# 64 experts' gate and up: weights as moving operand, token-major product, transpose, and a joined accumulation

**Profiler page.** How to read it: one execution, slowest core, us unless ns; L and a number is a source line. 1 busy time by engine, 2 the same in 40 slices (tenths; PEclk the granted TensorE clock), 3 DMA queues, 4 the chain that set the end, 5 groups by cost and what they waited for, 6 DMA issues and landing times.

```text
span 2885.0 us, 61365 instructions
## 1 busy us (share of the span) xinstructions
PE 2683.8 (93%) x23589; PEld 2252.2 (78%) x23589; DVE 2253.3 (78%) x6197; ACT 1060.5 (37%) x1558; POOL 808.1 (28%) x830
## 2 busy tenths in 40 slices
PE   3799999999999999999999999999999999966998
PEld 2678888888888888888888888888888888735887
DVE  4478888888888888888888888888888888733555
ACT  3234344444444344434443344444444343221111
POOL 1000123222232232222322223222232232344344
PEclk9999999999999999999999999999999999967999
DMA  6276344444444434433444334444444432265776
GB/s 193 69 190 165 93 131 134 118 111 104 114 120 112 109 104 111 113 101 98 112 112 108 95 101 112 105 99 102 104 104 101 100 91 52 50 167 145 192 183 134
DMA packets 322215, 336.10 MB, mean 117 GB/s; under 512 B 46676, under 2 KB 302751, under 8 KB 321412
## 3 DMA queue, kind: packets, MB, share of 16 engines
q1 hardware_dynamic: 286404, 307.37, 41.1%
q0 software_dynamic: 33792, 18.52, 3.9%
q10 hardware_dynamic: 1728, 6.29, 0.7%
HBM read 191.65 MB, written 221.81 MB: 143 GB/s over the span
## 4 chain that ended last, share of the span: by engine, by line
PE 75%; DVE 15%; issue 3%; another core or an unknown queue 2%; ACT 1%; POOL 0%; DMA 0%; SPq 0%; DVEq 0%; POOLq 0%; ACTq 0%
PE mixp L1338 32%; PE attn_out L1274 6%; DVE nm L929 5%; PE first L1240 5%; PE second L1258 4%; DVE hid L1021 4%; PE mixp L1443 4%; PE misc L1211 3%; PE misc L1169 3%; PE misc L1374 2%; PE misc L1248 2%; PE second L1455 2%; PE misc L1223 2%; PE misc L1413 2%; PE misc L1285 2%
## 5 line engine op out<-in xcount | busy, mean ns | idle before, releaser
L640 POOL DMA_INDIRECT expert_slots<-row_mem,sidx x512 | 506.3, 989 | 1084.5 <-PE first L1240 773.5
L755 ACT ACTIVATE exps<-second 128x1024 f32<-128x1024 f32 x512 | 525.7, 1027 | 750.6 <-PE second L1258 732.8
L1338 PE MATMUL mixp<-w_h,r_part_h 128*128 128x256 f32 x3072 | 667.3, 298 | 10.9 <-DVE hid L1021 6.3
L929 DVE TENSOR_REDUCE nm<-first 128x4 f32<-128x1024 f32 x508 | 618.9, 1218 | 24.5 <-PE first L1240 21.1
L1338 PE MATMUL mixp<-w_h,r_part_l 128*128 128x256 f32 x3072 | 610.7, 280 | 0.0
L1338 PE MATMUL mixp<-w_l,r_part_h 128*128 128x256 f32 x3072 | 610.2, 280 | 0.0
L1338 PEld LDWEIGHTS mixp<-w_h,r_part_h 128*128 128x128 f32 x3072 | 468.7, 189 | 61.3 <-DVE hid L1021 22.4
L1338 PEld LDWEIGHTS mixp<-w_l,r_part_h 128*128 128x128 f32 x3072 | 469.6, 188 | 0.0
L1338 PEld LDWEIGHTS mixp<-w_h,r_part_l 128*128 128x128 f32 x3072 | 469.6, 188 | 0.0
L1021 DVE SCALAR_TENSOR_TENSOR x_mem<-mixp,C,x_mem 128x256 f32<-128x256 f32 x768 | 334.8, 478 | 69.9 <-PE mixp L1338 66.0
L1021 DVE SCALAR_TENSOR_TENSOR hid<-mixp,C,hid 128x256 f32<-128x256 f32 x704 | 301.6, 476 | 110.3 <-PE mixp L1338 110.2
(11 more groups left out here) (234 smaller groups left out, 3737.2 us busy)
## 6 DMA issues: line engine op xcount, KB each, us to landing
kst<-k_parts SPq DMA_DIRECT2D x256, 192.0 KB
qst<-q_parts SPq DMA_DIRECT2D x256, 192.0 KB
q_parts<-nat_h SPq DMA_DIRECT2D x128, 256.0 KB
k_parts<-ctx_part_h SPq DMA_DIRECT2D x64, 256.0 KB
k_parts<-nat_h SPq DMA_DIRECT2D x64, 256.0 KB
q_parts<-nat_l SPq DMA_DIRECT2D x64, 256.0 KB
exps<-in_wgu SPq DMA_DIRECT2D x30, 384.0 KB
expert_slots<-row_mem SPq DMA_DIRECT2D x16, 642.0 KB, 6.4
```

The lines of the kernel that those rows point to most:

```text
L640: pool.e.indirect_dma_start(out=slots_dram, out_offset=bass.IndirectOffsetOnAxis(ap=sidx[b % 2][:, t, k:k + 1], axis=0), in_=row[b % 2][:, ...
L755: act.e.activation(exps[:, j % NU, :, :, :].rearrange("p k t s -> p (k t s)"), second[:, :, :].rearrange("p k s -> p (k s)"), ACT.Exp, sca ...
L929: dve.e.tensor_reduce(nm[u % 2][:, :, 2 * j:2 * j + 2].rearrange("p t k -> p k t"), (mixp_mem if in_mixp(b, kind, j) else first)[:, :, :]. ...
L1338: m = pe.e.matmul(mixp[q % 2][:, t * D:(t + 1) * D], src[i][:, dt, t * P:(t + 1) * P], wmix[n][j][:, l, dt, :], start=(k == 0), stop=(k == ...
```

**Old kernel.**

| | before |
|---|---|
| median of 3 runs | 2884.8 us |
| profiled execution, its own time | 2886.73 us |
| span of its trace | 2885.0 us |
| TensorE matmul busy | 2683.8 us (93%) |
| VectorE busy | 2253.3 us (78%) |
| ScalarE busy | 1060.5 us (37%) |
| GpSimd busy | 808.1 us (28%) |
| mean granted TensorE clock | 0.981 |
| chain that ended last: PE, DVE, issue | 75%, 15%, 3% |

**Computes.**

```python
xb = x_buf[:E * C].reshape(E, C, -1)          # E = 64 experts, C = 128 rows, 256 columns
g = jnp.einsum('ecd,edf->ecf', xb, w_gate)    # f = 192
u = jnp.einsum('ecd,edf->ecf', xb, w_up)
h = jax.nn.silu(g) * u
y = jnp.einsum('ecf,efd->ecd', h, w_down).reshape(E * C, -1)
contrib = y[safe] * (flat_w * valid.astype(flat_w.dtype))[:, None]
routed = jax.ops.segment_sum(contrib, tok, num_segments=T)
return routed + shared
```

**Change tried.**

- Gate and up: instead of four products with weights as the stationary operand (96 columns each) and the 128 rows passing, the transposed rows stand and the 384 weight columns pass. The result is token-major (128 x 384 instead of 4 times 96 x 128).
- Silu and the product follow in that layout; the routing weight is multiplied in there (one three-operand instruction of VectorE), not after the down projection.
- A new piece `e_swap` transposes the product (two transposes of 128 x 96), and ScalarE copies it to SBUF.
- The sum over common rows is a third matmul into the same PSUM bank as the down projection, so VectorE's scale and add become one copy.
- The down projection is one turn later (`e - 3`), and the matrices of equal rows have four buffers instead of two; their reuse waits for the down projection of four experts before.

```diff
-    for e in range(NE + 2):
+    for e in range(NE + 3):
...
-        if e >= 2:
-            yield ("e_down", e - 2)
+        if 0 <= e - 2 < NE:
+            yield ("e_swap", e - 2)
+        if e >= 3:
+            yield ("e_down", e - 3)
...
+        htok = [xdT[:, i, 0:2 * FC] for i in range(2)]
-        same = [hid[:, i, 0:P] for i in range(2)]
+        same = [hid[:, i, k * P:(k + 1) * P] for k in range(2) for i in range(2)]
...
 scalar: e_gate
                     act.wait_ge(t_eg, e + 1)
+                    act.wait_ge(t_es, e - 1)
+                    act.wait_ge(t_dn, NB)
+                    act.e.activation(htok[e % 2], mixp[e % 2][:, 0:2 * FC], ACT.Silu).then_inc(a_silu, 1)
+                elif what == "e_swap":
+                    e, = a
+                    act.wait_ge(t_es, e + 1)
                     act.wait_ge(t_ed, e - 1)
                     act.wait_ge(t_dn, NB)
-                    v = mixp[e % 2][0:FC, :].rearrange("p (u f s) -> p u f s", u=2, f=2)
-                    act.e.activation(ehid[e % 2], v[:, 0], ACT.Silu).then_inc(a_silu, 1)
+                    act.e.copy(ehid[e % 2], bank1[1][0:FC, 0:2 * P].rearrange("p (f s) -> p f s", f=2)).then_inc(a_hT, 1)
 vector: e_same, e_gate, e_down
-                    dve.wait_ge(t_dup, e - 2)
+                    dve.wait_ge(t_ed, e - 3)
                     dve.wait_ge(t_ht, NB)
-                    dve.e.tensor_scalar(same[e % 2], attn_out[:, 0:P], low_no, None, ALU.is_equal).then_inc(v_same, 1)
+                    dve.e.tensor_scalar(same[e % 4], attn_out[:, 0:P], low_no, None, ALU.is_equal).then_inc(v_same, 1)
...
-                    dve.e.tensor_tensor(ehid[e % 2], ehid[e % 2], v[:, 1], ALU.mult).then_inc(v_eh, 1)
+                    dve.e.scalar_tensor_tensor(htok[e % 2], htok[e % 2], erow[e % NX][:, D + e:D + e + 1],
+                                               mixp[e % 2][:, 2 * FC:4 * FC], ALU.mult, ALU.mult).then_inc(v_eh, 1)
...
-                    if e:
-                        dve.e.tensor_scalar(ey[e % NY], y, w, None, ALU.mult).then_inc(*seq.up())
-                        dve.wait_ge(v_seq, seq.n)
-                        dve.wait_ge(t_dup, e)
-                        dve.e.tensor_tensor(ey[e % NY], ey[e % NY], bank1[1][:, 0:D], ALU.add).then_inc(v_ey, 1)
-                    else:
-                        dve.e.tensor_scalar(ey[e % NY], y, w, None, ALU.mult).then_inc(v_ey, 1)
+                    dve.e.tensor_copy(ey[e % NY], bank2[e % 2][:, 0:D]).then_inc(v_ey, 1)
 tensor: e_gate, e_swap, e_down
-                    for u in range(2):
-                        for f in range(2):
-                            j = 2 * u + f
-                            for dt in range(DT):
-                                m = pe.e.matmul(mixp[e % 2][0:FC, j * P:(j + 1) * P],
-                                                w[:, u, dt, f * FC:(f + 1) * FC], exT[e % 4][:, dt, :],
-                                                start=(dt == 0), stop=(dt == DT - 1))
+                    for dt in range(DT):
+                        m = pe.e.matmul(mixp[e % 2][:, 0:4 * FC], exT[e % 4][:, dt, :], w[:, :, dt, :], start=(dt == 0),
+                                        stop=(dt == DT - 1))
                     m.then_inc(t_eg, 1)
+                elif what == "e_swap":
+                    e, = a
+                    pe.wait_ge(v_eh, e + 1)
+                    pe.wait_ge(a_hT, e)
+                    pe.wait_ge(v_max, 4 * HALVES)
+                    for f in range(2):
+                        m = pe.e.transpose(bank1[1][0:FC, f * P:(f + 1) * P], htok[e % 2][:, f * FC:(f + 1) * FC], ident)
+                    m.then_inc(t_es, 1)
                 elif what == "e_down":
                     e, = a
-                    pe.wait_ge(v_eh, e + 1)
+                    pe.wait_ge(a_hT, e + 1)
...
                     for f in range(2):
-                        m = pe.e.matmul(bank2[e % 2][:, 0:D], ehid[e % 2][:, f, :], w[:, f, :],
-                                        start=(f == 0), stop=(f == 1))
-                    m.then_inc(t_ed, 1)
+                        m = pe.e.matmul(bank2[e % 2][:, 0:D], ehid[e % 2][:, f, :], w[:, f, :], start=(f == 0),
+                                        stop=(f == 1 and e == 0))
                     if e:
                         pe.wait_ge(v_ey, e)
                         pe.wait_ge(v_same, e)
-                        pe.wait_ge(v_max, 4 * HALVES)
-                        pe.e.matmul(bank1[1][:, 0:D], same[e % 2], ey[(e - 1) % NY], start=True, stop=True).then_inc(
-                            t_dup, 1)
+                        m = pe.e.matmul(bank2[e % 2][:, 0:D], same[e % 4], ey[(e - 1) % NY], start=False, stop=True)
+                    m.then_inc(t_ed, 1)
```

More of the change, by code:

```diff
@@ L355, in build @@
             sem(f"pe_{n}") for n in ("dt", "logits", "pos", "up", "swap", "down", "e_turn", "e_gate", "e_down"))
-        t_same, t_dup = sem("pe_same"), sem("pe_dup")
+        t_same, t_es = sem("pe_same"), sem("pe_expert_swap")
+        a_hT = sem("act_expert_hT")
         t_s1, t_mx, t_s2, t_av, t_out = (sem(f"pe_{n}") for n in ("s1", "mx", "s2", "av", "out"))
@@ L1112, in vector_program @@
                     dve.wait_ge(t_same, e)
-                    dve.wait_ge(t_dup, e - 2)
+                    dve.wait_ge(t_ed, e - 3)
                     dve.wait_ge(t_ht, NB)
-                    dve.e.tensor_scalar(same[e % 2], attn_out[:, 0:P], low_no, None, ALU.is_equal).then_inc(v_same, 1)
+                    dve.e.tensor_scalar(same[e % 4], attn_out[:, 0:P], low_no, None, ALU.is_equal).then_inc(v_same, 1)
                     dve.wait_ge(v_same, e)
-                    dve.e.tensor_reduce(id_flag, same[e % 2], AX_X, ALU.max).then_inc(*seq.up())
+                    dve.e.tensor_reduce(id_flag, same[e % 4], AX_X, ALU.max).then_inc(*seq.up())
                     dve.wait_ge(v_seq, seq.n)
@@ L1125, in vector_program @@
                     e, = a
-                    v = mixp[e % 2][0:FC, :].rearrange("p (u f s) -> p u f s", u=2, f=2)
+                    dve.wait_ge(c_er[e % NX], 16 * (e // NX + 1))
                     dve.wait_ge(a_silu, e + 1)
-                    dve.e.tensor_tensor(ehid[e % 2], ehid[e % 2], v[:, 1], ALU.mult).then_inc(v_eh, 1)
+                    dve.e.scalar_tensor_tensor(htok[e % 2], htok[e % 2], erow[e % NX][:, D + e:D + e + 1],
+                                               mixp[e % 2][:, 2 * FC:4 * FC], ALU.mult, ALU.mult).then_inc(v_eh, 1)
                 elif what == "e_down":
                     e, = a
-                    y, w = bank2[e % 2][:, 0:D], erow[e % NX][:, D + e:D + e + 1]
                     dve.wait_ge(t_ed, e + 1)
```

**Effect.** The edit saved 1.5% of the run time.

| | before | after |
|---|---|---|
| median, us | 2885.38 (8 runs) | 2842.87 (7 runs) |
| lowest to highest, us | 2882.57 to 2890.95 | 2837.46 to 2845.8 |
| ratio, 95% interval | | 0.9847 [0.9836, 0.9858] |
| profiled execution, its own time | 2886.73 | 2839.27 |
| span of its trace | 2885.0 | 2837.5 |

The kernel is 42.5 us faster by the medians; the interval of the ratio allows 41 to 47 us. The loop over the experts is 45.2 us shorter in the two traces; it also began 2.2 us earlier in the one profiled execution.

What follows compares the result with a forecast made beforehand. TensorE was taken to set the expert loop's pace: 3.37 - 0.44 + 0.22 = 3.15 us a turn, 0.74 less, 44 us over some 60 turns against 1 us extra, giving 2842 us; DMA waits raised it to 2845, range 2834 to 2866.

Steps and rivals of the forecast that it cites:

- waits on DMA: In the expert loop: DMA share would rise from 0.78 to 0.96, some waits expected, likeliest time 2845 instead of 2842 us.
- The stall: TensorE's idle time before the row-number transpose, waiting for VectorE's matrix of equal rows; four buffers remove about 0.52 us per turn.
- Gate and up: TensorE's gate and up matmuls: 16 instructions of 128 columns become four of 384, 1.75 to 1.31 us, 0.44 us less.
- Two transposes: Added to TensorE's turn in the expert loop; forecast to cost 0.22 us, as two took in the early turn.
- Silu, the product and the new copy: In the expert loop: each has a turn before TensorE needs it, so should stay hidden, adding no time.
- The turn at the end: The extra turn at the end of the expert loop, forecast to cost about 1 us.

**Why the prediction was right.**

The prediction was 2845 us, from a sum of 2842 us with some 3 us added for waits on DMA; 2842.87 us was measured. The runs of the changed kernel lie between 2837.46 and 2845.8 us, so the time alone does not decide between the two figures; the trace does, in the last point below. The main cause of the measured outcome: TensorE sets the pace of the loop over the 64 experts, and its turn went from 3.89 to 3.14 us, some 60 times, which makes 45 us in the loop. Point by point:

- **The stall was to go, 0.52 us of each turn.** Before, VectorE built the matrix of equal rows only after the last matmul of the same turn had freed its buffer, and TensorE waited for that matrix. VectorE's idle time before this instruction, in the loop (line, engine, operation, operands, count; busy, mean ns; idle time before and what ended it), before and after:

```profile
L1115 DVE TENSOR_SCALAR hid<-attn_out,qst 128x128 f32<-128x128 f32 x63 | 22.1, 351 | 106.9 <-PE first L1462 103.8 <-issue 1.7 <-PE attn_out L1429 1.3
```

```profile
L1124 DVE TENSOR_SCALAR hid<-attn_out,qst 128x128 f32<-128x128 f32 x63 | 21.7, 344 | 1.8 <-PE attn_out L1432 1.8
```

L1462 of the kernel before is that last matmul. With four buffers and the later wait alone, the rest of the kernel unchanged, the turn fell from 3.89 to 3.37 us and the time from 2887.28 to 2855.51 us. This is the larger part of the gain, 31.8 us. The prediction had the new wait point at a turn long past; in the changed kernel it is for the last matmul of the turn just before, and that was early enough. The profile named only 0.30 us of idle time there; the modelled ends of the matmuls around it cover the rest (the two transposes ahead of it are shown as 0.38 us, where the next start follows after 0.22 us in a turn without the stall). The size came from comparing a stalled turn with an early one that had no stall, and not from the idle column.
- **Gate and up were to lose 0.44 us.** They lost 1.75 - 1.29 = 0.46 us. Weights as the standing operand filled 96 of 128 columns of the array and took four products of 128 rows for each half of the contraction, 512 passing columns; with the rows standing it is 384. That is 25% less, and the time fell by 26%. By the Trainium skill ("TensorE: Matmul & The Clock Gate", section "Back-to-back issue gap", and "FP8 and Floating Point Precision", section "TensorE Precision Notes") an isolated warm matmul of N columns takes N / 2.4 + 2.5 ns before the next can start, and true FP32 takes four passes; an estimate by both is 650 ns for 384 columns. The trace agrees, although its matmuls stand in a dense stream: 1.29 / 2 = 0.645 us for one matmul of the program, at a granted clock of 1.00.
- **Two transposes were to cost 0.22 us.** They cost 0.22 us.
- **Silu, the product and the new copy were to stay hidden.** They did: TensorE is busy for 100.00 of 100 us in the steady stretch, and its list of waits names neither ScalarE nor VectorE in the loop. With the layout, the transposes, the joined bank and the longer pipeline, but with the stall put back, the kernel took 2874.28 us, 13.0 us less than before; 0.46 - 0.22 = 0.24 us over 60 turns makes 14. How these 13 us divide between the layout and the joined bank (the sum over common rows goes into the bank of the down projection) is read from the traces only, as no run took them apart: the matmul of common rows takes 0.43 us of TensorE's turn in its own bank and in the joined one, which leaves the gain to the layout.
- **The turn at the end was to cost about 1 us.** From the start of the last gate to the start of the last scatter it is 2833.70 - 2825.01 = 8.7 us after and 7.6 us before, so 1.1 us.
- **What did not come are the waits on DMA, for which 3 us were set aside.** The share did rise to 0.94, as worked out (0.96), but TensorE's waits inside the loop come to a single one of 0.6 us, for the rows of the fourth expert. Without any weight loads in the loop the share was 0.55, that same wait was there with 1.9 us, and the kernel took 2842.94 us, which is no different. The loads have slack here: a row load landed 4.3 us (median) after its issue, and the last one was issued at 2809.98 us for rows that TensorE transposed at 2821.88, 11.9 us or nearly four turns later. A share of 0.94 was demand for transfers, and it would have become time only if a consumer had waited.

DMA's density did show, off the path. GpSimd, which issues the scatters of results, now waited for earlier scatters to land. From 2645 to 2800 us its group (line, engine, operation, count; busy, mean; idle before and releasers) went from the first row, before, to the second, after:

```profile
L651 POOL DMA_INDIRECT out<-x_mem,sidx x41 | 63.5, 1548 | 96.9 <-DVE x_mem L1142 81.7 <-issue 15.3
```

```profile
L655 POOL DMA_INDIRECT out<-x_mem,sidx x50 | 77.4, 1548 | 80.0 <-DMA out<-x_mem,sidx 33.8 <-DVE sidx L1128 27.9 <-issue 10.3
```

GpSimd waited 33.8 us for scatters where it had waited for none. With the weight loads left out of the loop it again waited for none in the same stretch, so it was the weight loads beside them that held the scatters up. Six result buffers stand between GpSimd and VectorE, and neither VectorE nor TensorE waited for a scatter.

**What to carry to other kernels.**

When one engine sets the pace, price a stall by comparing a stalled round with a round that ran free, not by the idle time in the profile; here 0.30 us of idle stood for 0.52 us, and two more buffers and a later wait brought 31.8 us, and the new layout with what goes with it 13.0 us. For a product of few rows, count the passing columns both ways round: standing blocks that do not fill the array (96 of 128) can cost more than a transpose of the result (0.46 us against 0.22 us). A DMA share near one is no reason by itself to expect waits; look for a consumer that waits, and how far ahead its loads are issued.

**What the runs showed of the hardware that was not expected.**

The DMA share does not follow the bytes. In the changed kernel's steady 100 us, the queues read:

```profile
DMA packets 15270, 23.29 MB, mean 233 GB/s; under 512 B 2094, under 2 KB 9892, under 8 KB 15263
## 3 DMA queue, kind: packets, MB, share of 16 engines
q1 hardware_dynamic: 10729, 19.39, 64.8%
q0 software_dynamic: 4534, 3.81, 29.2%
```

The software queue, which carries the scatters, takes 29.2% of the engines' time for 3.81 of 23.29 MB. With the weight loads left out it took 34.6% for 3.84 MB, so its packets became no quicker when the engines were freer, although GpSimd then no longer waited for scatters to land; the runs do not show why. The weight loads, 14.1 of the 19.39 MB, account for 45.0 of the 64.8 points. A share of 0.94 therefore stood for 233 GB/s, and a share of 0.55 for 92 GB/s.
